# Attention with routed experts: the weighted sums of a head group in one visit of TensorE instead of two

### Which function is being tuned?

```python
raw = jnp.einsum('bhid,bhjd->bhij', q, k)
scores = sips_alpha[0] * jnp.tanh(raw / sips_beta[0])
scores = scores + lam * hamming[:, None, :, :]      # low-rank in tanh(x @ hex_w.T)
scores = scores + lat                               # low-rank in tanh(x @ q6_w.T)
scores = jnp.where(causal[None, None], scores, -jnp.inf)
attn = jax.nn.softmax(scores, axis=-1)
out = jnp.einsum('bhij,bhjd->bhid', attn, v)
...
h = jax.nn.relu(jnp.einsum('td,efd->etf', xf, W1) + b1[:, None, :])
y = jnp.einsum('etf,edf->etd', h, W2) + b2[:, None, :]
out = y[expert_idx, jnp.arange(xf.shape[0])]
```

### Which lines change?

The call for key tile 0 moves from the step with c = 1 to the step with c = 2, just ahead of the call for the other key tiles. Its waits move with it (the mask's first part, the bank `pv` being free, the values). The matmuls and their order among themselves stay the same. In steps with c = 1 the jobs of bank `misc` then follow the scores directly.

```diff
                 for name in jobs_at(b, i, "p"):
                     job(b, name, (n - 4) // NC)
                 if Q > 0:
-                    if c == 1:
+                    if c == 2:
                         weigh_first(Q - 1, BEFORE[b, i]["p"])
-                    if c == 2:
                         weigh_others(Q - 1)
                 for name in jobs_at(b, i, "m"):
                     if name == "mixed":
```

### What does the profiler show before the change?

How to read it: one execution, slowest core, us unless ns; L and a number is a source line. 1 busy time by engine, 2 the same in 40 slices (tenths; PEclk the granted TensorE clock), 3 DMA queues, 4 the chain that set the end, 5 groups by cost and what they waited for, 6 DMA issues and landing times.

```text
span 905.5 us, 18488 instructions
## 1 busy us (share of the span) xinstructions
PE 723.0 (80%) x6294; PEld 409.8 (45%) x6294; DVE 487.6 (54%) x1305; ACT 659.4 (73%) x679; POOL 301.8 (33%) x351
## 2 busy tenths in 40 slices
PE   0379436677589898989898989899998989897666
PEld 0268113223155554646464646454555545553222
DVE  2763587567364645455555555555555554545152
ACT  0112028767579887888888887889898979899993
POOL 8000007777624242323232323333232413232221
PEclk9999999999899999999999999999999999999897
DMA  8642548757567777667676757585867577634582
GB/s 212 225 159 93 149 109 228 228 175 208 160 140 208 174 196 185 181 182 202 171 200 172 204 161 196 159 198 170 194 184 191 173 174 205 164 112 109 100 243 82
DMA packets 107584, 157.98 MB, mean 174 GB/s; under 512 B 13406, under 2 KB 74744, under 8 KB 104952
## 3 DMA queue, kind: packets, MB, share of 16 engines
q1 hardware_dynamic: 99464, 140.87, 59.1%
q0 software_dynamic: 4352, 8.95, 2.9%
q10 hardware_dynamic: 3664, 6.87, 2.2%
HBM read 106.85 MB, written 48.75 MB: 172 GB/s over the span
## 4 chain that ended last, share of the span: by engine, by line
PE 49%; DVE 14%; ACT 7%; issue 3%; POOL 0%; DMA 0%; ACTq 0%; POOLq 0%
PE pv L703 15%; PE raw L653 8%; ACT S L873 5%; PE misc L790 5%; PE pv L783 4%; PE pv L728 4%; DVE oT L995 3%; DVE rest L922 3%; DVE hid L983 3%; PE misc L733 2%; PE raw L642 2%; ACT raw L864 2%; PE pv L790 2%; PE misc L768 2%; PE pv L748 1%
## 5 line engine op out<-in xcount | busy, mean ns | idle before, releaser
L873 ACT ACTIVATE S<-raw,par 128x1024 f32<-128x1024 f32 x320 | 355.5, 1111 | 118.0 <-PE raw L653 117.5
L864 ACT ACTIVATE raw<-raw 128x1024 f32<-128x1024 f32 x320 | 325.9, 1019 | 33.6 <-PE raw L642 33.6
L653 PE MATMUL raw<-QS,LK 63*128 63x512 bf16 (+3 forms) x1024 | 199.4, 306 | 37.2 <-ACT S L873 36.1
L642 PE MATMUL raw<-QS,RK 64*128 64x512 bf16 (+3 forms) x1024 | 200.0, 307 | 13.6 <-DMA RK<-k_parts 13.6
L703 PE MATMUL pv<-S,V 128*9 128x512 f32 (+3 forms) x2048 | 174.8, 461 | 27.9 <-DVE hid L983 10.6
L1164 POOL TENSOR_SCALAR_AFFINE_SELECT S<-S 128x512 f32<-128x512 f32 x64 | 40.5, 633 | 332.2 <-ACT S L873 332.0
L653 PEld LDWEIGHTS raw<-QS,LK 63*128 63x128 f16 x1024 | 72.6, 95 | 162.3 <-ACT S L873 98.1
L995 DVE COPY oT<-pv 128x512 f32<-128x512 f32 x64 | 44.3, 692 | 137.5 <-PE pv L703 137.5
L1189 POOL DMA_INDIRECT y_by_token<-ysb,idt x72 | 69.6, 966 | 86.8 <-DVE ysb L990 75.0
L703 PEld LDWEIGHTS pv<-S,V 128*9 128x9 f32 x2048 | 44.7, 91 | 89.4 <-issue 68.6
L642 PEld LDWEIGHTS raw<-QS,RK 64*128 64x128 bf16 x1024 | 73.4, 96 | 17.4 <-DMA RK<-k_parts 14.5
(11 more groups left out here) (200 smaller groups left out, 884.5 us busy)
## 6 DMA issues: line engine op xcount, KB each, us to landing
w<-w_transposed_b SPq DMA_DIRECT2D x72, 320.0 KB, 4.8
w<-w_transposed_b SPq DMA_DIRECT2D x72, 258.0 KB, 3.8
QS<-q_parts SPq DMA_DIRECT2D x48, 256.0 KB
RK<-k_parts SPq DMA_DIRECT2D x48, 256.0 KB
QS<-a_parts SPq DMA_DIRECT2D x16, 480.0 KB, 5.0
QS<-ah_parts SPq DMA_DIRECT2D x16, 480.0 KB, 7.5
q_parts<-partsQ SPq DMA_DIRECT2D x16, 384.0 KB, 2.6
k_parts<-partsK SPq DMA_DIRECT2D x16, 384.0 KB, 3.2
```

What stands on the lines that cost most here:

```text
L642: m = mm(raw[n % NBUF][:, col:col + T - qs], RK[b % 2][:, h, kt * P:(kt + 1) * P], QS[b % 2][0:RK_ROWS, h, qs:T], start=col // T not in ba ...
L653: yield mm(raw[n % NBUF][:, col:col + T - qs], LK[b % 2][LIN0:ROWS, kt * P:(kt + 1) * P], QS[b % 2][LIN0:ROWS, h, qs:T], start=False, stop ...
L864: nc.scalar.activation(x, x, ACT.Tanh).then_inc(t_done, 1)
L873: nc.scalar.activation(S[:, Q % 2, c, :], raw[n % NBUF][:], ACT.Exp, scale=par[:, 0:1]).then_inc(e_done, 1)
```

### How long did it take before?

| | before |
|---|---|
| median of 3 runs | 909.26 us (905.19 to 910.76) |
| profiled execution: its time, its span | 907.45 us, 905.5 us |
| TensorE matmul busy | 723.0 us (80%) |
| ScalarE busy | 659.4 us (73%) |
| VectorE busy | 487.6 us (54%) |
| GpSimd busy | 301.8 us (33%) |
| mean granted TensorE clock | 0.97 |
| chain that ended last | TensorE 49%, VectorE 14%, ScalarE 7% |
| the two visits (L703) on that chain | 15% of the span |

### What happened to the run time?

Run time went up by 3.6%.

The changed kernel takes 939.77 us (937.53 to 940.43) beside 907.23 us of the kernel before: ratio 1.0359, 95% interval 1.0323 to 1.0396. It is slower by about 33 us, and lies inside the forecast of 936 us (918 to 948). The profiled execution has a span of 935.6 us.

A forecast was written before the change was run, and what follows sets the result against it. TensorE and ScalarE were taken to hand each chunk to one another, neither running far ahead. Losses of 23 and 9 us, less 5 us, sum to +27 us; the forecast was 936 us, between 918 and 948.

The forecast's parts named there:

- Hidden at chunk 1, exposed at chunk 2: Key tile 0's visit: mostly hidden beside the Exp at chunk 1, not at chunk 2; a group loses 0.8 or 1.0 us.
- The wait for the hidden layer is given back: One group per expert batch: first visit's wait for VectorE, 10.6 us in 12 waits, hides; group about 0.15 us better.
- VectorE's split of k into parts: Another group of each expert batch: the wait for this split hides partly, estimated loss 0.3 us.
- The 12 expert batches: Each loses 0.8 + 1.0 + 0.3 - 0.15 = 1.95 us, the 12 of them 23 us.
- The four other batches: ScalarE sets the pace; sums plus scores overrun a 2.13 us chunk by 0.55 us in 16 groups: 9 us.
- TensorE's waits for GpSimd's mask: Waits of 8.8 us at 8 first visits may vanish by about half: -5 us.
- The strongest way to no loss: All 10.6 and 8.8 us of waits vanish and slack in ScalarE's queue absorbs longer visits: about 908 us.

### Why the forecast of a slower kernel was right, and which of its terms were not

**The cause.** The move made each group's work for TensorE at chunk 2 longer than ScalarE could bridge. A batch has four groups of five chunks of scores. TensorE adds the linear terms to a chunk and ScalarE then takes its Exp; in between, TensorE multiplies the weighted sums of the group before, in one visit or two. Before, key tile 0 took 1.04 us at chunk 1 beside an Exp of 1.11 us for which TensorE had to wait anyway, and the other key tiles 1.48 us at chunk 2. After, all four key tiles take 2.34 us at chunk 2, the linear terms of chunk 3 stand behind them, and the Exp of chunk 3 starts 2.67 us after the Exp of chunk 2 instead of 1.96. That is 0.71 to 0.75 us in 50 of the 63 groups that the move touches, among them 47 of the 48 in the expert batches; what chunk 1 gives back stands against it. With key tile 0 multiplied at chunk 1 and once more at chunk 2 the kernel took 955.8 us, and an expert batch four times 0.86 us longer, just what the visit had grown by; so an empty chunk 1 is not what costs. With key tile 0 cut to a quarter of its columns it took 905.3 us with that part at chunk 1 and 904.6 us with it at chunk 2, so neither is a late start: the length of the visit is. Nothing of this shows in busy times (TensorE 723.0 us before and 722.1 after); it shows in ScalarE's wait for the linear terms, 117.5 us before and 145.9 after.

**"Hidden at chunk 1, exposed at chunk 2": right.** The forecast took 0.8 us where chunk 1 has another job and 1.0 us where it has none, and measured are 0.67 and 0.87. One thing made it too large: the whole visit was taken as 1.04 + 1.48 = 2.5 us, and run in one piece it takes 2.34, so that chunk 2 grows by 0.86 us and not by 1.0. In the fourth group the linear terms of chunks 2 and 3 were 1.95 us apart and are 2.82 apart now, 0.87 more, which is the whole loss of that group. In the third, TensorE starts chunk 2 1.17 us after the start of the Exp before it instead of 1.35, which gives back 0.18 us, close to the 0.2 us that the forecast had; 0.86 - 0.18 is the 0.67 measured to a hundredth.

**"The wait for the hidden layer is given back": right, and more of it than said.** In the second group of an expert batch that wait (0.88 us in 12 batches) went away and chunk 1 became 1.10 us shorter; against 0.72 at chunk 2 that is 0.38 us better, where 0.15 was forecast. Moving the visit in that group alone gave 902.1 us, with each expert batch 0.38 us shorter. In the first group, where the first visit had waited 0.20 us for VectorE's split of k into parts, the loss was 0.49 us, not 0.3, because only 0.23 us came back.

**The 12 expert batches: 15.5 us, not 23.** At the full clock it is 1.65 us a batch, not 1.95. A further 4.5 us was not seen at all: in three of these batches of the kernel before, the clock had fallen behind the wait for the hidden layer and cost 1.5 us each. The move took that away.

**The four other batches: about 14 us, not 9 - 5 = 4.** This is the term that was furthest off. The forecast had ScalarE setting the pace at 2.13 us a chunk, the plain sum of its two instructions; they overlap, and the pace is 1.93 to 1.95 us, so a long visit costs 0.74 us there and not 0.55. (The Trainium skill, "ScalarE: Activation LUTs", section "What ACT_TABLE_LOAD costs", says that back-to-back instructions of this kind overlap by about 93 ns; the trace agrees, with 2.13 us of durations in 1.93 us for two.) The forecast also gave back 5 us of TensorE's waits for GpSimd's mask. These waits did shrink (8.8 to 1.6 us), but not the time: in batches 0 and 1, where six of the eight had been, chunk 1 became 9.4 us shorter in sum and chunk 2 10.8 us longer, at a lower clock, and the two batches came out 2.6 us longer. How much of the 2.6 us is the move's is open, as batches 0 and 1 differed by 2.0 and 2.7 us between profiles of kernels that do the same in them. What was missed is the granted clock. In batches 14 and 15 TensorE was busy only 0.61 to 0.80 us in 2.00 ahead of slow visits, the clock went to 0.50, and a visit at that clock took 4.23 us instead of 2.34. With the idle gaps of these two batches filled by copies of the first product, batch 15 went from 48.4 to 40.9 us, its clock from 0.75 to 0.96, and the kernel from 939.8 to 929.4 us. Of the 11.4 us that the two batches lost, 8 x 0.74 = 5.9 are the length of the visits. The other 5.5 us are put down to the clock as what is left; filling the gaps won back 8.8 us there, more than 5.5, as the kernel before had lost some in batch 15 too (clock 0.84).

**The sum.** 15.5 + 14 us and some tenths at the ends make the 30.1 us between the two profiles. The forecast's 27 us was near it by luck: 7.5 us too much for the expert batches met 10 us too little for the others.

**The strongest way to no loss did not happen.** It wanted ScalarE's stock to take up the longer visits. In the expert batches that stock is one Tanh that ScalarE can do meanwhile: between the end of the Exp of chunk 2 (423.14) and the start of that of chunk 3 (424.71) it has a Tanh of 1.02 us, and waits 0.66 us.

**The two levels of the clock.** In the last group of batch 14 the granted clock stood at 0.50 with the visit at 4.23 us, and elsewhere in the same kernel at 1.00 with the visit at 2.34. The Trainium skill, "TensorE: Matmul & The Clock Gate", Part 1, lists these two states of the clock and says that "the default state is throttled, and activity releases the throttle"; the trace agrees, and the two batches filled with copies, with more matmuls in a shorter time, agree too. The Trainium skill, "TensorE: Matmul & The Clock Gate", section "A second HAM failure mode: psum-queue depth-cycling", tells of a kernel in which short idles between groups of matmuls were enough to make the clock swing. The trace agrees: ahead of that slow visit TensorE's waits for the Exp were 1.33, 1.33 and 1.20 us long.

### What carries over to other kernels?

Where two engines pass work to each other with a stock of one chunk, the length of a piece matters more than the sum of the pieces: fit each piece into the time that the other engine's stock covers (here a visit of 1.70 us cost 0.1 us, one of 2.34 us cost 0.72 us), and put it where the engine would wait anyway. Decide it place by place: moving the visit in the one group of four where it had waited made the kernel 4 us faster, moving it in all made it 33 us slower. And cost TensorE's work at the clock that the stretch is granted, above all in stretches where it has little to do.

### What did the runs show of the hardware that was not expected?

- Less work for TensorE can cost time: with three quarters of one product left out, the expert batches gained 16 us, and the batches in which TensorE has little to do (the first two and the last two) took 6.4 and 7.3 us more at lower clocks (0.78 and 0.83 instead of 0.97 and 0.91, and 0.85 and 0.66 instead of 0.96 and 0.84), so the kernel stayed at 905 us. More work can gain it: redundant copies in two batches made the kernel 10 us faster.
- The same wait at the same place (0.87 to 0.96 us, once in each of 12 expert batches) was followed by a lower clock in only three of them, batches 4, 8 and 12, for 1.5 us each. What picks these is open. The placing of such falls also moved between kernels that do the same in the batch concerned: batch 14 took 41.97 us in the kernel before and 44.62 with the visit moved only in expert batches, and batches 0 and 1 took 105.9 and 108.0 us there. Each of these is a single profile.
- Two visits of 1.04 and 1.48 us took 2.34 us as one.
